# Repeated edges by joined bit sets, and one matmul for each tile of edges in place of two

### Which function is being tuned?

```python
h = x @ W_enc.T + b_enc
for l in range(2):
    m = jnp.concatenate([h[src], h[dst]], axis=-1)
    m = jax.nn.relu(m @ Wm1[l].T + bm1[l]) @ Wm2[l].T + bm2[l]
    agg = jax.ops.segment_sum(m, dst, num_segments=6250)
    upd = jnp.concatenate([h, agg], axis=-1) @ Wu[l].T + bu[l]
    h = layer_norm(h + upd, gamma[l], beta[l])
return layernorm(x + h @ W_out.T + b_out)
```

### What was edited?

The search for repeats no longer compares keys. Each edge gets a bit for its source window (two int32 words), and six steps join the bits of the 1, 2, 4, ... 32 edges before it that have the same target; an edge is a repeat if its own bit is in the joined set. In the pair stage places count to 64 and not to 128, so that ones, source columns (49) and places (64) fit one weight, `picks`, and the packed values (18 columns) and targets (42) one moving operand, `given`: 9 matmuls a row in place of 18. `given`'s value columns are made for 10 rows at a time. ScalarE takes the packed values out of PSUM, two copies a row; before, VectorE did that once for 45 rows. The early chunks are 4 and not 9, and a piece of the other 9 follows every pair.

```diff
+PACK = 10
+HALVES = 2 * CAP_TILES
+GOODS = 3 * HALVES
...
-EARLY_CHUNKS = 9
+EARLY_CHUNKS = 4
...
-        rep = sb("rep", [128, 128, 2 * ROW_TILES], bf16, pro)
+        rep = sb("rep", [128, 64, 2 * ROW_TILES], bf16, pro)
...
-        goods = sb("goods", [128, 2, CAP_TILES, 3, SEG * ROW_TILES], bf16, tiles1)
-        oh_d = sb("oh_d", [128, 2, SPAN, 2 * ROW_TILES], bf16, tiles1)
-        oh_s = sb("oh_s", [128, 2, 128, 2 * ROW_TILES], bf16, tiles1)
-        oh_p = sb("oh_p", [128, 2, 128, 2 * ROW_TILES], bf16, tiles1)
-        packed = sb("packed", [128, SEG * CAP_TILES, 3], fp32, tiles1)
+        given = sb("given", [128, 2, GOODS + SPAN, PACK * ROW_TILES], bf16, tiles1)
+        in_half = sb("in_half", [128, HALVES, PACK * ROW_TILES], bf16, tiles1)
+        picks = sb("picks", [128, 2, 128, 2 * ROW_TILES], bf16, tiles1)
+        packed = sb("packed", [128, 2, SEG * CAP_TILES, 3], fp32, tiles1)
...
-        t_ps, pack_ps = ps[:, 0:4, :], ps[:, 4:6, :]
-        lrel_ps = ps[:, 4:6, :]
+        row_ps, lrel_ps = ps[:, 0:6, :], ps[:, 4:6, :]
...
-                    k, first_j = r // SEG, (r % 2) * ROW_TILES
-                    if r % SEG == 0 and k >= 2:
-                        pe.wait_ge(pack_taken, k - 1)
+                    if r >= 6:
+                        pe.wait_ge(t_row_added, r - 5)
+                        pe.wait_ge(row_packed, r - 5)
                     for j in range(ROW_TILES):
-                        to = (r % SEG) * CAP_TILES * 3
-                        col = (r % SEG) * ROW_TILES + j
-                        last = mm(pack_ps[:, k % 2, to:to + CAP_TILES * 3], oh_p[:, q, :, first_j + j],
-                                  goods[:, k % 2, :, :, col:col + 1].rearrange("p t v o -> p (t v o)"),
+                        col = (r % PACK) * ROW_TILES + j
+                        last = mm(row_ps[:, r % 6, 0:GOODS + SPAN], picks[:, q, :, (r % 2) * ROW_TILES + j],
+                                  given[:, r // PACK % 2, :, col:col + 1].rearrange("p v o -> p (v o)"),
                                   start=(j == 0), stop=(j == ROW_TILES - 1))
-                    if r % SEG == SEG - 1 or r == R - 1:
-                        last.then_inc(pack_ready, 1)
-                    if r >= 4:
-                        pe.wait_ge(t_row_added, r - 3)
-                    for j in range(ROW_TILES):
-                        last = mm(t_ps[:, r % 4, 0:SPAN], oh_s[:, q, :, first_j + j], oh_d[:, q, :, first_j + j],
-                                  start=(j == 0), stop=(j == ROW_TILES - 1))
-                    last.then_inc(t_row_ready, 1)
+                    last.then_inc(row_ready, 1)
 
             pe.wait_ge(rep_ready, 1)
             left = list(P.late)
             for i in range(NP):
                 pair(i)
-                if i % 2 and left:
+                if left:
                     late_piece(*left.pop(0))
...
+            def take_row(r):
+                k, e = r // SEG, r % SEG * CAP_TILES
+                act.wait_ge(row_ready, r + 1)
+                if r % SEG == 0 and k >= 2:
+                    act.wait_ge(ix_ready, k - 1)
+                halves = row_ps[64:128, r % 6, 0:GOODS].rearrange("p (e h v) -> p e h v", h=2, v=3)
+                go(packed[0:64, k % 2, e:e + CAP_TILES, :], halves[:, :, 0, :], ACT.Copy)
+                go(packed[64:128, k % 2, e:e + CAP_TILES, :], halves[:, :, 1, :], ACT.Copy).then_inc(row_packed, 1)
+
+            left = list(P.late)
+            for i in range(NP):
+                for r in range(2 * i, min(2 * i + 2, R)):
+                    take_row(r)
+                if left:
+                    late_copy(*left.pop(0))
+            for what, at in left:
+                late_copy(what, at)
...
-            here, before1, before64 = dst_r[:, HALO:], dst_r[:, HALO - 1:HALO + RUN - 1], dst_r[:, 0:RUN]
-            V.tensor_tensor(gap[:, 0, :], here, before1, ALU.subtract)
-            V.tensor_tensor(gap[:, 1, :], here, before64, ALU.subtract)
+            whole, gap = HALO + RUN, back[:, :, 0:RUN]
+            V.tensor_tensor(gap[:, 0, :], dst_r[:, HALO:], dst_r[:, HALO - 1:whole - 1], ALU.subtract)
+            V.tensor_tensor(gap[:, 1, :], dst_r[:, HALO:], dst_r[:, 0:RUN], ALU.subtract)
+            V.memset(ones_i[:, :], 1)
             link(V.tensor_scalar(src_r[:, :], src_r[:, :], 129.0, 129.0, ALU.mult, ALU.add))
-            V.tensor_scalar(key_i[:, :], dst_r[:, :], 3, 6, ALU.bitwise_and, ALU.logical_shift_left)
+            V.tensor_tensor(step_in[:, 1:], dst_r[:, 1:], dst_r[:, 0:whole - 1], ALU.subtract)
             link(V.tensor_scalar(src_r[:, :], src_r[:, :], 14, None, ALU.logical_shift_right))
-            V.tensor_reduce(found[:, 0:2], gap[:, :, :], AX.X, ALU.min)
-            link(V.tensor_tensor(key[:, 0, :], key_i[:, :], src_r[:, :], ALU.add))
-            link(V.tensor_copy(key[:, 1, 0:HALO + RUN - 1], key[:, 0, 1:HALO + RUN]))
-            mine = spread_cols(key[:, 0, HALO:], 4)
-            pitch = 2 * (HALO + RUN)
-            for b in range(HALO // 4):
-                half, at = b % 2, HALO - 8 - 8 * (b // 2)
-                earlier = bass.AP(key, half * (HALO + RUN) + at, [[pitch, 128], [2, 4], [1, RUN]])
-                if b == 0:
-                    link(V.tensor_tensor(same[:, 0, :, :], mine, earlier, ALU.is_equal))
-                else:
-                    link(V.tensor_tensor(same[:, 1, :, :], mine, earlier, ALU.is_equal))
-                    link(V.tensor_tensor(same[:, 0, :, :], same[:, 0, :, :], same[:, 1, :, :], ALU.max))
-            link(V.tensor_tensor(same[:, 0, 0:2, :], same[:, 0, 0:2, :], same[:, 0, 2:4, :], ALU.max))
-            V.tensor_tensor(dup[:, :], same[:, 0, 0, :], same[:, 0, 1, :], ALU.max).then_inc(dup_ready, 1)
+            link(V.tensor_reduce(found[:, 0:2], gap, AX.X, ALU.min))
+            V.tensor_scalar(second[:, :], src_r[:, :], 32.0, -1.0, ALU.is_ge, ALU.mult)
+            link(V.tensor_scalar(src_r[:, :], src_r[:, :], 31, None, ALU.bitwise_and))
+            V.tensor_scalar(within[0][:, 1:], step_in[:, 1:], 0.0, -1.0, ALU.is_equal, ALU.mult)
+            link(V.tensor_tensor(bit[:, :], ones_i[:, :].broadcast_to([128, whole]), src_r[:, :], ALU.logical_shift_left))
+            link(V.tensor_tensor(own[:, 1, :], bit[:, :], second[:, :], ALU.bitwise_and))
+            link(V.tensor_tensor(own[:, 0, :], bit[:, :], own[:, 1, :], ALU.bitwise_xor))
+            held, reach, now = own, 1, 0
+            while reach < HALO:
+                here = within[now][:, reach:]
+                masked = V.tensor_tensor(back[:, :, reach:], held[:, :, 0:whole - reach],
+                                here.rearrange("p (o k) -> p o k", o=1).broadcast_to([128, 2, whole - reach]), ALU.bitwise_and)
+                if reach == 1:
+                    V.tensor_copy(seen[:, :, 0:1], own[:, :, 0:1])
+                if 2 * reach < HALO:
+                    to = 2 if now == 1 else 1
+                    V.tensor_tensor(within[to][:, 2 * reach:], within[now][:, 2 * reach:], within[now][:, reach:whole - reach],
+                                    ALU.bitwise_and)
+                    now = to
+                link(masked)
+                link(V.tensor_tensor(seen[:, :, reach:], held[:, :, reach:], back[:, :, reach:], ALU.bitwise_or))
+                held, reach = seen, 2 * reach
+            mine = within[0][:, HALO:]
+            link(V.tensor_tensor(back[:, :, HALO:], seen[:, :, HALO - 1:whole - 1],
+                                 mine.rearrange("p (o k) -> p o k", o=1).broadcast_to([128, 2, RUN]), ALU.bitwise_and))
+            link(V.tensor_tensor(back[:, :, HALO:], back[:, :, HALO:], own[:, :, HALO:], ALU.bitwise_and))
+            link(V.tensor_tensor(bit[:, HALO:], back[:, 0, HALO:], back[:, 1, HALO:], ALU.bitwise_or))
+            V.tensor_scalar(dup[:, :], bit[:, HALO:], 0.0, None, ALU.not_equal).then_inc(dup_ready, 1)
...
-            V.tensor_scalar(p_i[:, 0:P.tiles], pos[:, 0:P.tiles], 127, None, ALU.bitwise_and)
-            V.tensor_scalar(lt_i[:, 0:P.tiles], pos[:, 0:P.tiles], 7, None, ALU.logical_shift_right)
+            V.tensor_scalar(p_i[:, 0:P.tiles], pos[:, 0:P.tiles], 63, None, ALU.bitwise_and)
+            V.tensor_scalar(lt_i[:, 0:P.tiles], pos[:, 0:P.tiles], 6, None, ALU.logical_shift_right)
...
-            link(V.memset(oh_s[:, :, :, :], 0.0))
-            link(V.memset(oh_s[:, :, 0:1, :], 1.0))
+            link(V.memset(picks[:, :, 0:64, :], 0.0))
+            link(V.memset(picks[:, :, 0:1, :], 1.0))
...
-                for k in range(P.segs):
-                    if k * SEG // 2 == i:
-                        at = slice(k * n_seg, k * n_seg + min(SEG, R - k * SEG) * ROW_TILES)
-                        if k >= 2:
-                            dve.wait_ge(pack_ready, k - 1)
-                        for j in range(CAP_TILES):
-                            for v, of in enumerate((s1, sl, rel1)):
```

(65 more changed lines are left out.)

### What does the profiler show before the change?

One profiled execution on the slowest core, in us unless ns is written; L12 is line 12 of the kernel. 1 busy time (PEld: TensorE's weight loads), 2 busy tenths in 40 slices (PEclk: granted clock), 3 DMA queues, 4 the chain that ended last, 5 costly groups with the idle time before them and its releaser, 6 DMA issues. The chain is left out here.

```text
span 2584.8 us, 34827 instructions
## 1 busy us (share of the span) xinstructions
PE 2029.8 (79%) x11206; PEld 1511.7 (58%) x11206; DVE 2117.4 (82%) x2983; ACT 1559.6 (60%) x1538; POOL 1236.3 (48%) x1094
## 2 busy tenths in 40 slices
PE   6839887738788878888888784787887888888887
PEld 3428777726566665655666563565655656565565
DVE  9998899948878878786887762699898989888884
ACT  2400000047777778776777763587787877777773
POOL 2000000057656657465665612676676766666640
PEclk7555555567978879797887786689899999889886
DMA  4411000075555555465555535565555556555541
GB/s 167 136 49 37 28 25 12 3 247 158 169 152 173 176 162 170 149 177 161 173 155 161 166 83 185 163 179 168 161 169 154 164 164 179 163 169 162 157 116 36
DMA packets 209244, 360.53 MB, mean 139 GB/s; under 512 B 83101, under 2 KB 134561, under 8 KB 209057
## 3 DMA queue, kind: packets, MB, share of 16 engines
q1 hardware_dynamic: 128538, 241.89, 30.4%
q0 software_dynamic: 34560, 70.85, 10.9%
q10 hardware_dynamic: 45960, 45.49, 5.2%
HBM read 311.84 MB, written 46.25 MB: 139 GB/s over the span
## 5 line engine op out<-in xcount | busy, mean ns | idle before, releaser
L597 POOL DMA_INDIRECT rows<-a_table,src_ix x1080 | 1223.3, 1133 | 1261.9 <-issue 877.4
L853 PE MATMUL ps<-oh,a_win 128*128 128x508 f32 (+1 forms) x2548 | 903.8, 469 | 201.8 <-ACT oh L1097 93.6
L853 PEld LDWEIGHTS ps<-oh,a_win 128*128 128x128 f32 x2548 | 502.9, 219 | 379.3 <-issue 128.1
L1097 ACT ACTIVATE oh<-oh,part 128x2032 fp32r<-128x2032 f32 (+3 forms) x338 | 612.9, 1813 | 11.0
L1095 ACT ACTIVATE oh<-tb,part 128x2032 fp32r<-128x2032 bf16 (+3 forms) x338 | 608.5, 1800 | 10.9 <-issue 7.2
L1423 DVE TENSOR_TENSOR t_sum<-ps,bt_c 128x1016 f32<-128x1016 f32 (+3 forms) x442 | 495.5, 1125 | 48.7 <-PE ps L853 48.2
L1447 DVE SCALAR_TENSOR_TENSOR d_acc<-t_sum,d_acc 128x1016 f32<-128x1016 f32 (+2 forms) x416 | 469.0, 1127 | 10.1
L1113 ACT ACTIVATE pre<-pre 128x384 f32<-128x384 f32 x360 | 186.8, 520 | 393.5 <-DVE pre L1463 363.2
L879 PEld LDWEIGHTS ps<-oh_e,pre 128*128 128x128 f32 x2160 | 328.6, 217 | 34.0 <-issue 7.0
L879 PE MATMUL ps<-oh_e,pre 128*128 128x42 f32 x2160 | 322.3, 297 | 10.2 <-ACT pre L1113 5.2
L1475 DVE TENSOR_TENSOR acc<-acc,ps 128x42 f32 x360 | 70.1, 195 | 240.0 <-PE ps L879 236.3
(11 more groups left out here) (169 smaller groups left out, 1923.2 us busy)
## 6 DMA issues: line engine op xcount, KB each, us to landing
tb<-t_dram SPq DMA_DIRECT2D x288, 508.0 KB
lrel_w<-lrel_dram SPq DMA_DIRECT2D x90, 384.0 KB
rows<-a_table,src_ix POOLq DMA_INDIRECT x1080
ap_dram<-a_parts ACTq DMA_DIRECT2D x50, 256.0 KB
a_win<-ap_dram SPq DMA_DIRECT2D x14, 896.0 KB, 17.2
b_win<-b_table SPq DMA_DIRECT2D x360, 31.5 KB
b_table<-b_parts ACTq DMA_DIRECT2D x100, 84.0 KB
a_table<-a_full ACTq DMA_DIRECT2D x50, 128.0 KB, 2.3
```

The costliest lines, as they stand in the source:

```text
L597: pool.indirect_dma_start(out=rows[:, n % ROW_SLOTS, t * FEAT:(t + 1) * FEAT], out_offset=None, in_=a_table[layer][:, :], in_offset=bass.I ...
L853: last = mm(out, a_win[:, s, t, :], oh[:, gg % OH_SLOTS, at:at + w], start=(t == 0), stop=(t == A_PARTS - 1 and not mixed))
L1097: go(made, made, ACT.Relu, bias=part[:, 5:6], scale=-1.0).then_inc(oh_ready, 1)
```

### How fast was the old version?

| | before |
|---|---|
| median of 3 runs | 2601.74 us |
| profiled execution, its time | 2586.67 us |
| profiled execution, its span | 2584.8 us |
| VectorE busy | 2117.4 us, 82% |
| TensorE busy, mean granted clock | 2029.8 us, 79%; 0.784 |
| ScalarE busy | 1559.6 us, 60% |

### What did the forecast say?

The prediction took VectorE to limit the prologue and the layers to stay unchanged; search 44, pairs 34 and copies 3 less 5 us of new waits gave 76 us saved, so 2525 us, with 2500 to 2553 holding it 8 times in 10.

### Faster or slower?

Change in run time: -2.5%.

The changed kernel takes 2529.85 us (median of 4 runs, 2526.96 to 2540.05) where the kernel before took 2601.18 us beside it: ratio 0.9748, with a 95% interval of 0.9700 to 0.9795. It is faster, by about 71 us in the medians.

The account below looks back on a forecast made before the run.

Parts of the forecast that it names:

- the main cause: Stages ahead of the layers: the search saves 44 us and the pairs 34 us, most of it on the path.
- one term: Pair stage: new waits, as TensorE takes on five more chunks of tables, cost perhaps 5 us.
- 128 and 84: Search for repeats on VectorE: about 128 us with the old compares, about 84 us with the new joins.
- this gain: Search for repeats: the new search saves 44 us, with VectorE taken as the limit in the prologue.
- not 32: Pair stage: 34 us saved by the pairs and 3 us by the copies, less 5 us of new waits.
- 54 us off the place one-hot: Pair stage: the one-hot shrinks from 2,304 to 1,152 elements, each of 90 falling from 1.345 to about 0.745 us.
- the values: Pair stage on VectorE: values of every 10 rows cost 2.2 us, 18 times, 40 us, where the old cost 20.
- the copies: Pair stage: copies out of PSUM that go from VectorE to ScalarE save some 3 us.
- new waits: Pair stage: TensorE stays just under VectorE, so new waits cost perhaps 5 us.
- 270 of VectorE's 280 us: Pair stage: TensorE's work estimated near 270 us against 280 us for VectorE, so TensorE stays just under.
- The strongest way to slower: Pair stage: moved chunks and 360 ScalarE copies in series with the pairs, 80 + 97 us against 81 saved, 2698 us; slower 0.05.
- The chunks' half of it: Pair stage: the five moved chunks, about 16 us each, come in series with the pairs, 80 us.

### Why was the prediction right?

The prediction was 2525 us, 2500 to 2553, and faster with a chance of 0.93. The kernel took 2529.85 us, 0.9748 of the time before (0.9700 to 0.9795). The direction, the size and the main cause were right; one term was mis-sized, and one condition was not seen.

The main cause is that VectorE gets through the two stages ahead of the layers sooner: the search takes it 84.6 us in place of 129.4, and the place one-hot 67.1 in place of 121.0. The layers start 67.4 us earlier, and the traces split this, step by step: the new search alone brings 8.0 us, the new pair stage on top of it, still with nine early chunks, 39.6, and four early chunks in place of nine the last 19.8.

**A shorter search counts because TensorE's early work was shortened with it.** The search took VectorE 129.4 us before (15.55 to 144.90 us) and takes 84.6 after (13.42 to 98.03). 128 and 84 had been forecast, from the 1.88 us of an int32 pass of 1,664 elements. But the prediction held that this gain was on the path by itself, since VectorE was busy 49 of every 50 us. It was not: TensorE, with nine chunks of tables ahead of the pairs, could turn (transpose) the search's result only at 146.7 us, 1.8 us after the old search ended. In the kernel before, the search's last pass, the turning, and VectorE's first use of what was turned stand so:

```profile
143.84 1.02 DVE L1201 TENSOR_TENSOR dup<-same 128x1664 bf16<-128x1664 bf16 x1
146.72 1.57 PE L706 MATMUL ps<-ident,dup 128*128 128x128 bf16 x13 [0.47 <-ACT b_parts L962]
155.81 2.67 DVE L1224 SCALAR_TENSOR_TENSOR first<-ps,fits 128x512 bf16<-128x512 f32 x4
```

TensorE's own wait of 0.47 us there is for ScalarE's last copy of the early chunks. Between the first and the last line VectorE had other passes to do, so that a faster search could gain about 7.5 us (155.8 less the end of the turning, 148.3) before it ran into TensorE. With the new search alone in the kernel before, VectorE waited 36.4 us for TensorE, the layers started 8.0 us earlier, and the time was the same within its interval (ratio 0.9940 to 1.0011). The chunks that the prediction booked only as a cost are what lets the 45 us through: with nine of them early in the changed kernel VectorE waits 39.5 us for the search's result. That the change moved them was planned; that the search's gain hung on it was not foreseen, and in this the forecast was lucky.

**The pair stage gave 19.6 us, not 32.** The prediction took 54 us off the place one-hot (measured: 121.0 to 67.1 us, 53.9), added 20 us for the values (measured: 20.4 to 35.1, 14.7), took off 3 us for the copies and added 5 us for new waits. The first three were near; the copies were 2.3 us. The rows of before for the values, the copies and the waits:

```profile
L1303 DVE TENSOR_TENSOR acc<-acc,ps 50x42 f32 x180 | 33.8, 188 | 31.7 <-PE ps L738 16.3 <-DVE acc L1303 15.4
...
L1282 DVE SCALAR_TENSOR_TENSOR goods<-lt,s 128x405 bf16<-128x405 bf16 x12 | 6.8, 570 | 0.1
L1282 DVE SCALAR_TENSOR_TENSOR goods<-lt,sl 128x405 bf16<-128x405 bf16 x12 | 6.8, 570 | 0.0
L1282 DVE SCALAR_TENSOR_TENSOR goods<-lt,rel 128x405 bf16<-128x405 bf16 x12 | 6.8, 569 | 0.0
...
L1309 DVE COPY packed<-ps 128x405 f32<-128x405 f32 x4 | 2.3, 566 | 0.0
```

The waits were mis-sized: VectorE waits 41.5 us for the row matmuls where it waited 16.3, 25 us more and not 5. With 2.5 us less of the row adds' wait for each other (15.4 to 12.9) the sum is 53.9 - 14.7 + 2.3 - 25.2 + 2.5 = 18.8 us, where the stage shows 19.6.

**Why the waits were mis-sized: TensorE doesn't stay under VectorE.** The prediction put it at 270 of VectorE's 280 us over the whole stage. Measured are 283.80 us to 255.33, and the average hides the rest: while table pieces are left (134.5 to 375 us) TensorE is busy 231.55 of 240.5 us, VectorE 192.42; the slack of the last 70 us comes too late. Set to six early chunks, the wait falls to 30.6 us and the layers start 10.0 us earlier; set to nine, it falls to 19.3 us and the pair stage is 19.4 us shorter. So 22.2 of the 25.2 us come from the 40 pieces that moved, and each of them costs the stage 0.5 to 0.6 us. TensorE had room for two of those chunks where they cost nothing: it sat idle for 21.2 us before the search was done, and with six early chunks the result was turned from 104.5 us on, still before VectorE wanted it (109.0):

```profile
104.47 1.57 PE L711 MATMUL ps<-ident,dup 128*128 128x128 bf16 x13 [0.47 <-ACT b_parts L959]
```

That kernel took 2521.58 us, 0.9684 of the kernel before (0.9622 to 0.9745), though that interval overlaps the one of the change.

**Half the matmuls didn't halve TensorE's work.** In the kernel before a row's nine products of 9 columns took about 0.55 us and its nine of 42 columns 0.73, from start to start:

```profile
446.64 0.72 PE L730 MATMUL ps<-goods,oh_p 128*128 128x9 bf16 x9 [2.05 <-DVE oh_s L1293]
447.22 0.92 PE L738 MATMUL ps<-oh_d,oh_s 128*128 128x42 bf16 x9
447.95 0.68 PE L730 MATMUL ps<-goods,oh_p 128*128 128x9 bf16 x9
448.49 0.91 PE L738 MATMUL ps<-oh_d,oh_s 128*128 128x42 bf16 x9
```

The nine of 60 columns that replace both take about 1.0 us (18 in 1.96). At a granted clock of 0.50 they cost 110 ns each, and that is neither the weight nor the width alone: with the 60 columns side by side in SBUF, the memory that TensorE reads from, the same 18 took 1.20 us at the same clock, while steps of 36 and of 180 bytes took the same 2.0 us. The Trainium skill, SBUF — State Buffer, section Door 1: The DMA port swizzle, says that "each access that crosses to a new line pays a penalty", with lines of 16 bytes; the three layouts agree with it (1.99 and 1.96 us at steps that leave the line each time, 1.20 us at a step of 2 bytes), but no step between 2 and 36 bytes was run.

**The strongest way to slower didn't come.** It was that 360 ScalarE copies and the moved chunks come in series with the pairs, through the PSUM banks. With every copy made twice, some 63 us more of ScalarE's time, the pair stage grew by 4.0 us. The chunks' half of it, 80 us, came as far as the 19.4 us by which the pair stage shrinks when five of them are early again.

### What carries over to other kernels?

Where two engines finish a stage within a few microseconds of each other, a faster one gains only up to the other: look for the wait that would end last once the first is gone, and move the other engine's work as well. Work moved into a stage "where TensorE has slack" is to be weighed against that slack while the work is there, not against the stage's mean; one piece after every pair filled TensorE to 96%, and two chunks fewer gave 10 us back ahead of the layers. Merging matmuls saved their weight loads, not their columns: with the moving operand's columns 36 bytes or more apart, nine of 60 columns took about 1.0 us where nine of 9 and nine of 42 together had taken 1.28. A dense layout is only worth it if the engine that writes it isn't slowed (here from 0.54 to 3.50 us an instruction).

### What did the runs show of the hardware?

TensorE's matmul with 60 bf16 columns and a new weight each time took 110 ns at a granted clock of 0.50 with columns 36 or 180 bytes apart, and 67 ns with columns side by side; in three of the 90 pairs of the dense layout the clock was granted at 0.95 to 1.00, and a matmul took 67 ns there too. VectorE pays the other way: a bf16 compare of 756 elements took 540 ns with 18 results side by side, and 3,496 ns with every result 120 bytes from the last.
